# Mixing products of both heads of a pair in one go of sixty, scaled by one instruction; the next batch's latents moved

**Profile.** One profiled execution on the slowest core, in us unless ns is written; L12 is line 12 of the kernel. 1 busy time (PEld: TensorE's weight loads), 2 busy tenths in 40 slices (PEclk: granted clock), 3 DMA queues, 4 the chain that ended last, 5 costly groups with the idle time before them and its releaser, 6 DMA issues.

```text
span 1000.6 us, 26278 instructions
## 1 busy us (share of the span) xinstructions
PE 955.4 (95%) x9099; PEld 855.5 (86%) x9099; DVE 858.9 (86%) x2316; ACT 777.1 (78%) x2209; POOL 555.5 (56%) x745
## 2 busy tenths in 40 slices
PE   5999999996999999999999999999999999999986
PEld 4888888895788899898989888988899898889875
DVE  5978787755689989998899999899989989999995
ACT  3544455433899889998999899899989988998883
POOL 3324243212787469648945975696489559844400
PEclk9999999996999999999999999999999999999999
DMA  9676666502267867896787687768867786877783
GB/s 309 205 225 192 199 192 183 155 22 74 46 114 137 165 132 133 144 179 110 144 146 162 111 157 162 141 127 151 164 123 143 146 162 113 152 127 141 143 154 82
DMA packets 400531, 146.82 MB, mean 147 GB/s; under 512 B 342672, under 2 KB 394256, under 8 KB 400400
## 3 DMA queue, kind: packets, MB, share of 16 engines
q1 hardware_dynamic: 399488, 144.75, 68.3%
q10 hardware_dynamic: 912, 0.39, 0.1%
HBM read 45.75 MB, written 16.78 MB: 62 GB/s over the span
## 4 chain that ended last, share of the span: by engine, by line
PE 64%; DVE 7%; issue 3%; ACT 2%; POOL 1%; POOLq 0%; DVEq 0%
PE bank L1097 22%; PE bank L1129 14%; PE bank L1201 10%; PE bank L1184 8%; PE bank L1135 5%; PE bank L1165 2%; DVE probs L1046 2%; DVE split L1077 2%; PE bank L1145 2%; ACT probs L982 1%; DVE mt_l L1019 0%; PE bank L1115 0%; DVE neg_max L1046 0%; DVE mixed L1063 0%; ACT q_tok L958 0%
## 5 line engine op out<-in xcount | busy, mean ns | idle before, releaser
L982 ACT ACTIVATE probs<-probs,neg_max 128x128 f32<-128x128 f32 (+3 forms) x512 | 292.8, 572 | 21.3 <-DVE neg_max L1046 19.0
L1046 DVE CUSTOM_DVE_ANT_0 probs<-bank,mask 128x128 f32<-128x128 f32 (+3 forms) x512 | 248.4, 486 | 60.1 <-PE bank L1097 50.5
L1077 DVE SCALAR_TENSOR_TENSOR split<-probs,split 128x768 f16<-128x768 f32 x252 | 249.0, 988 | 0.0
L801 POOL TENSOR_TENSOR q_turn<-q_tok,cos 128x256 f32<-128x256 f32 x124 | 113.4, 915 | 175.6 <-ACT q_tok L958 160.0
L991 ACT ACTIVATE split<-probs 128x768 f16<-128x768 f32 x252 | 187.6, 744 | 0.0
L1097 PE MATMUL bank<-keyt_h,qt_h 128*128 128x256 f32 (+2 forms) x384 | 146.6, 382 | 11.9 <-DVE neg_max L1046 8.7
L807 POOL TENSOR_TENSOR q_tok<-q_turn 128x256 f32<-128x256 f32 x124 | 129.7, 1046 | 9.7
L1201 PE MATMUL bank<-lat,turned 128*128 128x64 f16 x3840 | 134.2, 193 | 0.7 <-issue 0.6
L1097 PE MATMUL bank<-keyt_h,qt_l 128*128 128x256 f32 (+2 forms) x384 | 129.6, 337 | 0.0
L1097 PE MATMUL bank<-keyt_l,qt_h 128*128 128x256 f32 (+2 forms) x384 | 129.1, 336 | 0.0
L457 ACT ACTIVATE gelu<-bank,b1t 128x512 f32<-128x512 f32 x64 | 44.1, 689 | 108.0 <-PE bank L628 108.0
(11 more groups left out here) (136 smaller groups left out, 2469.9 us busy)
## 6 DMA issues: line engine op xcount, KB each, us to landing
w_in<-in_L_ffn_w SPq DMA_DIRECT2D x16, 1024.0 KB, 7.5
xs<-xt_scratch SPq DMA_DIRECT2D x28, 256.0 KB, 3.2
x_in<-in_L_attn_hidden_states SPq DMA_DIRECT2D x8, 512.0 KB, 5.1
xt_scratch<-xt_h SPq DMA_DIRECT2D x8, 512.0 KB, 5.5
xt_scratch<-xt_l SPq DMA_DIRECT2D x8, 512.0 KB, 6.4
z_scratch<-z SPq DMA_DIRECT2D x16, 256.0 KB, 3.7
gate<-z_scratch SPq DMA_DIRECT2D x16, 256.0 KB, 3.3
aside<-in_L_attn_hidden_states SPq DMA_DIRECT2D x16, 256.0 KB, 3.3
```

The source lines that it names most:

```text
L801: engine.tensor_tensor(q_turn[:, 0], tok, cos[:, t, :].unsqueeze(1).to_broadcast([P, GH, ROPE]), ALU.mult)
L982: act.activation(span, span, ACT.Exp, scale=-1.0, bias=neg_max[:, t:t + 1], accum_out=sums[:, h % 2, t:t + 1]).then_inc(s_probs, 1)
L1046: dve.tensor_tensor_reduce(out=probs[:, h % 2, home(t)], in0=score_bank[s % 2][:, 0:N], in1=mask[:, SEQ - N:SEQ], scale=-SCALE, scalar=-NE ...
L1077: dve.scalar_tensor_tensor(split[:, h % 2, 1, cols], probs[:, h % 2, cols], P_SCALE, split[:, h % 2, 0, cols], ALU.mult, ALU.subtract).the ...
```

**Old kernel.**

| what | value |
|---|---|
| median of 3 runs | 1000.57 us (1000.28 to 1002.07) |
| the profiled execution, its own time | 1002.41 us |
| its span in the trace | 1000.6 us |
| PE busy over the span | 955.4 us, 95% |
| DVE busy | 858.9 us, 86% |
| ACT busy | 777.1 us, 78% |
| POOL busy | 555.5 us, 56% |
| PE busy in 290 to 899 us, seven stretches of 87 us | 86.1 to 86.3 us of each |
| DVE busy in the same stretches | 78.8 to 80.9 us of each |
| granted PE clock in them | 1.00 |
| scaling of mixed values, DVE L1063 | 128 times, 419 ns the median |
| PEld L1097 waiting for DVE neg_max, 290 to 985 us | 20.7 us, 58 times |
| DVE probs L1046 waiting for PE L1097, 290 to 985 us | 46.0 us, 54 times |

**Computes.**

```python
q = rmsnorm(xn @ q_a_w.T, q_a_ln_w) @ q_b_w.T          # 16 heads of 128 + 64 (rotated)
c_kv, k_rope = split(xn @ kv_a_w.T)                     # 64 latents, 64 rotated
kv = rmsnorm(c_kv, kv_a_ln_w) @ kv_b_w.T                # 16 heads of k_nope 128, v 128
scores = causal(q_full @ k_full.T * SCALING)            # 512 x 512 for each head
attn = softmax(scores)
s = (attn @ v).reshape(B, S, NH * D_V) @ o_w.T
out = x + s * silu(ffn(xn))
```

**Change tried.** The mixing of both heads of a pair is now made in the step of the odd head (step 1 of 8), 60 matmuls in a row into the two halves of the bank; before, each head's 30 were made in its own step (5 and 1 of 8). DVE scales both heads by one instruction of 512 columns, in step 2 of 8, instead of two of 256. The latents of the next batch move from steps 9, 17, 25, 33 to 13, 21, 29, 37 of 64 (from step 1 to step 5 of 8), the last flip from 41 to 43, and the transposed query latents (`qlt_h`, `qlt_l`) get a second buffer. The number of matmuls is the same.

```diff
--- before.py
+++ after.py
@@ -58,7 +58,7 @@
 LAG_H, LAG_L = (4, 5), (6, 7)
 
 MIXED_TURN, PROJECT = 20, 24
-LATENT_STEPS, FLIP_STEPS = (9, 17, 25, 33), (21, 29, 37, 41)
+LATENT_STEPS, FLIP_STEPS = (13, 21, 29, 37), (21, 29, 37, 43)
 
 LAG_Q = 2
 TANH_STEP, GATE_STEPS, OUT_STEPS = 44, (46, 50), (17, 18)
@@ -672,8 +672,8 @@
     keys = sb("keys", [P, 2, HW])
     values = sb("values", [P, 2, KV_LORA])
     turn = sb("turn", [P, 2, 2, ROPE])
-    qlt_h = sb("qlt_h", [P, 2, SEQ], FP32R)
-    qlt_l = sb("qlt_l", [P, SEQ], FP32R)
+    qlt_h = sb("qlt_h", [P, 2, 2, SEQ], FP32R)
+    qlt_l = sb("qlt_l", [P, 2, SEQ], FP32R)
     keyt_h = sb("keyt_h", [P, 2, SEQ], FP32R)
     keyt_l = sb("keyt_l", [P, 2, SEQ], FP32R)
 
@@ -949,7 +949,7 @@
                                          scale=float(KV_LORA) ** -0.5, accum_out=mean_sq[:, at % 2, 1:2])
                 elif kind == "flip":
                     cols = slice(at * P, (at + 1) * P)
-                    act.copy(qlt_h[:, :, cols], ps[:, 0:2 * P].rearrange("p (a c) -> p a c", a=2))
+                    act.copy(qlt_h[:, b % 2, :, cols], ps[:, 0:2 * P].rearrange("p (a c) -> p a c", a=2))
                     if at == 0:
                         act.copy(keyt_f[:, b % 2, :], ps[:, 2 * P:3 * P])
                     ins = act.copy(keyt_h[:, b % 2, cols], ps[:, 2 * P:3 * P])
@@ -1002,9 +1002,9 @@
                 dve.wait_ge(s_work_hi, n + 1)
                 if kind == "flip":
                     cols = slice(at * P, (at + 1) * P)
-                    dve.tensor_tensor(qlt_l[:, cols], ps[:, 0:P], fp(qlt_h[:, 0, cols]), ALU.subtract)
-                    dve.tensor_tensor(qlt_h[64:P, 1, cols], ps[64:P, P:2 * P], fp(qlt_h[64:P, 1, cols]),
-                                      ALU.subtract)
+                    dve.tensor_tensor(qlt_l[:, b % 2, cols], ps[:, 0:P], fp(qlt_h[:, b % 2, 0, cols]), ALU.subtract)
+                    dve.tensor_tensor(qlt_h[64:P, b % 2, 1, cols], ps[64:P, P:2 * P],
+                                      fp(qlt_h[64:P, b % 2, 1, cols]), ALU.subtract)
                     ins = dve.tensor_tensor(keyt_l[:, b % 2, cols], ps[:, 2 * P:3 * P],
                                             fp(keyt_h[:, b % 2, cols]), ALU.subtract)
                 elif kind == "queryT":
@@ -1056,14 +1056,14 @@
                         if jobs[n][0] == "latent":
                             scale_queries(dve, *jobs[n][1:])
                 h = head_at(s, MIX + 1)
-                if h is not None:
+                if h is not None and h % 2:
+
                     dve.wait_ge(s_mix, 4 + h + 1)
                     dve.wait_ge(s_inv, h + 1)
-                    pair, half = h // 2 % 2, h % 2
-                    dve.tensor_tensor(mixed[:, pair, :, half * KV_LORA:(half + 1) * KV_LORA],
-                                      mix_bank[:, 0:TILES * KV_LORA].rearrange("p (t c) -> p t c", c=KV_LORA),
-                                      inv_sums[:, h % 4, :].unsqueeze(2).to_broadcast([P, TILES, KV_LORA]),
-                                      ALU.mult).then_inc(s_mix_free, 1)
+                    dve.tensor_tensor(mixed[:, h // 2 % 2, :, :].rearrange("p t (h c) -> p h t c", h=2),
+                                      mix_bank[:, :].rearrange("p (h t c) -> p h t c", h=2, t=TILES),
+                                      inv_sums[:, h % 4 - 1:h % 4 + 1, :].unsqueeze(3)
+                                      .to_broadcast([P, 2, TILES, KV_LORA]), ALU.mult).then_inc(s_mix_free, 2)
                 for part, cols in enumerate(PARTS):
                     h = head_at(s, LAG_L[part])
                     if h is not None and h >= BY_DMA and part == 1:
@@ -1122,9 +1122,9 @@
                         pe.wait_ge(*left(number["flip", b, t]))
                     rows, cols = slice(t * P, (t + 1) * P), slice(g * GW, (g + 1) * GW)
                     wq_h, wq_l = keep["wq_h"], keep["wq_l"]
-                    pairs = ((qlt_h[:, 0, rows], wq_h[:, 0, cols]), (qlt_h[:, 0, rows], wq_l[:, 0, cols]),
-                             (qlt_l[:, rows], wq_h[:, 0, cols]),
-                             (qlt_h[:, 1, rows], wq_h[:, 1, cols]), (qlt_h[:, 1, rows], wq_l[:, 1, cols]))
+                    q_h, q_l = qlt_h[:, b % 2, :, rows], qlt_l[:, b % 2, rows]
+                    pairs = ((q_h[:, 0], wq_h[:, 0, cols]), (q_h[:, 0], wq_l[:, 0, cols]), (q_l, wq_h[:, 0, cols]),
+                             (q_h[:, 1], wq_h[:, 1, cols]), (q_h[:, 1], wq_l[:, 1, cols]))
                     for i, (a, w) in enumerate(pairs):
                         ins = pe.matmul(ps[:, :], a, w, start=(i == 0), stop=(i == len(pairs) - 1))
                 elif kind == "queryT":
@@ -1186,22 +1186,24 @@
                                                 stop=(j == PAIRS - 1 and t % 2 == 1 and low == 1))
                             if j == PAIRS - 1 and t % 2 == 1 and low:
                                 ins.then_inc(s_projected, 1)
-                h = head_at(s, MIX)
-                if h is not None:
-                    if h < BY_DMA:
-                        pe.wait_ge(s_hi_turned[h % 2], 16 + 16 * (h // 2 + 1))
-                        pe.wait_ge(s_lo_turned[h % 2], 16 + 16 * (h // 2 + 1))
-                    else:
-                        pe.wait_ge(*left(number["probsT", h, len(BLOCKS) - 1]))
-                    pe.wait_ge(s_mix_free, h + 1)
-                    for t in range(TILES):
-                        for k in range(t + 1):
-                            row = h // HEADS % 2 * TILES + k
-                            for i, (part, of) in enumerate(((0, 0), (0, 1), (1, 0))):
-                                ins = pe.matmul(mix_bank[:, t * KV_LORA:(t + 1) * KV_LORA],
-                                                turned[:, h % 4, part * SPAN + START[t] + k, :], lat[:, row, of, :],
-                                                start=(k == 0 and i == 0), stop=(k == t and i == 2))
-                    ins.then_inc(s_mix, 1)
+                odd = head_at(s, MIX)
+                if odd is not None and odd % 2:
+                    pe.wait_ge(s_mix_free, odd)
+                    for h in (odd - 1, odd):
+                        if h < BY_DMA:
+                            pe.wait_ge(s_hi_turned[h % 2], 16 + 16 * (h // 2 + 1))
+                            pe.wait_ge(s_lo_turned[h % 2], 16 + 16 * (h // 2 + 1))
+                        else:
+                            pe.wait_ge(*left(number["probsT", h, len(BLOCKS) - 1]))
+                        for t in range(TILES):
+                            to = (h % 2 * TILES + t) * KV_LORA
+                            for k in range(t + 1):
+                                row = h // HEADS % 2 * TILES + k
+                                for i, (part, of) in enumerate(((0, 0), (0, 1), (1, 0))):
+                                    ins = pe.matmul(mix_bank[:, to:to + KV_LORA],
+                                                    turned[:, h % 4, part * SPAN + START[t] + k, :], lat[:, row, of, :],
+                                                    start=(k == 0 and i == 0), stop=(k == t and i == 2))
+                        ins.then_inc(s_mix, 1)
                 for n in at_step[s]:
                     make(n)
```

**Effect.** The edit cost 5.8% of the run time.

The changed kernel takes 1058.67 us (median of 4 runs, 1058.3 to 1058.84) where the kernel before takes 1000.82 us (4 runs, 1000.28 to 1002.07): a ratio of 1.0576, 95% interval 1.0557 to 1.0594. It is 58 us slower; the profiled span grew from 1000.6 to 1056.9 us.

A forecast was written before the change was run, and what follows sets the result against it. The prediction took a PE-DVE ring, closing once a pair of heads, as the bound; 34 us from pairs without latents plus 6 us from pairs with latents made 40 us more, hence 1040 us, range 1022 to 1053.

The forecast's parts named there:

- The direction: Whole kernel: slower by over 0.2%, chance 0.92; within 0.2%, 0.03; faster by over 0.2%, 0.05.
- the ring: PE and DVE waiting on each other once a pair of heads: 4.20 + 0.27 + 6.62 + 0.89 = 11.98 us, 1.16 more.
- Pairs without latents: Of the 36 pairs without latents, some 31 lose 1.16 us less a little each: 34 us.
- the last batch: Its last few pairs have no queries; their ring was taken as slack, so they were left out of the loss.
- The 0.89 us of products: The even head's mixing, moved from step 5 to step 1, adds 0.89 us to PE's leg, ahead of DVE's awaited scores.
- The 0.27 us for the longer scaling: Scaling 512 columns instead of 256 takes about 0.69 instead of 0.42 us; 0.27 of that falls into DVE's leg.
- Pairs with latents: 28 pairs whose latents now fill steps 3 to 5, where PE would idle: about 0.2 us lost each, 6 us.
- The way to the other side: DVE's work sets the period; single scaling saves 0.15 us a pair, 10 us over 64 pairs: 991 us; faster, chance 0.05.

**Why the prediction missed, point by point.**

**The main cause.** The change made the kernel 58 us slower, and 51 us come from one thing (the joined scaling added about 11 and the moved latents took 5 back): the thirty products of the even head were moved from step 5 to step 1 of 8. With only the two scalings joined the kernel took 1013.33 us (ratio 1.0116); with the even head's products moved to step 1 on top of that, and the latents still in their old steps, 1065.1 us (1.063); with the latents moved too, which is the whole change, 1058.67 us (1.0576). PE and DVE are tied in a ring that closes once a pair of heads: DVE's maximum of step 2, its scaling and low halves and its maximum of step 4 take 4.2 us before PE may write the scores of step 6; then PE's work up to the scores of the next step 2 took 6.62 us, for which DVE waits. The products in step 5 ran beside DVE's 4.2 us. In step 1 they stand in the other leg, and nothing takes their place beside DVE: pairs without latents went from 10.82 to 11.76 us, with PE idle 0.95 us before the scores of step 6. The counter-test: with the same sixty products in step 5, the single scaling behind them, three of the four latents in step 1 and the first three flips in step 7, the kernel took 1003.97 us (ratio 1.0016). With latents and flips left in step 5, as the change has them, it took 1032.87 us (1.0311), since a second ring, half a pair later, then held both. It is the place that costs, not making sixty products in a go.

**The direction and the ring: right.** The prediction said that PE, busy 86.1 us of every 87, was not alone the limit, and that the ring would lengthen. It did. By the busy shares alone (PE 95%, the same work after) nothing should have changed. The Trainium skill (Perfetto Trace Analysis, Identifying the Most-Contended Engine) says that matmul busy share is no good measure of how close TensorE is to its limit, since matmuls are pipelined. The traces here agree: in the stretch from 560 to 652 us PE was busy 91.1 of 92 us before and 86.3 of 92 after, a loss of 5% where the time of a batch grew by 7%.

**The size: 1040 us with a range to 1053 was forecast, 1058.67 came.** The forecast had two terms; the end was left out.
1. *Pairs without latents: 31 times 1.16 us, a little less, 34 us.* Measured: 3.8 us a batch in the four pairs without a latent, 27 us in seven batches, and 4.3 us in the last batch, 31 us. The 0.89 us of products held. The 0.27 us for the longer scaling was too much: DVE's leg grew by only 0.06 us (4.20 to 4.26). Before, DVE had to wait for PE's scores of step 3: the last of them ran from 616.77 to 617.16 us and the maximum began at 617.20, though the low half ahead of it (0.95 us from 616.15) had ended at 617.10:
```profile
616.77 0.39 PE L1097 MATMUL bank<-keyt_h,qt_l 128*128 128x512 f32 x1
```
```profile
617.20 0.69 DVE L1046 CUSTOM_DVE_ANT_0 probs<-bank,mask 128x512 f32<-128x512 f32 x1
```
So it began 1.05 us behind the start of that low half. In the changed kernel it began 0.86 us behind it (652.52 and 653.38). The longer scaling filled a wait. That the total of this term came so near is in part luck: 1.16 us a pair was 0.2 too much, and the 4.3 us of the last batch, whose rings were taken for slack, made up for it.
2. *Pairs with latents: 28 times 0.2 us, 6 us.* This is the step that failed. The prediction let the latents fill the gap beside DVE's leg, so that only 0.2 us a pair was lost, and left out what comes with them. Only the pair with a latent and no flip behaved so (0.28 us more). In the three pairs where a latent and a flip share a step the loss was 0.81, 0.82 and 0.90 us: the flip waits for a bank that DVE frees 0.5 us after its maximum of step 4, and then stands itself ahead of the scores of step 6, so both enter the ring. Together 2.8 us a batch, 20 us. With those three flips moved two steps later the kernel took 1048.15 us instead of 1058.67, and the last of these pairs 12.09 instead of 12.65 us.
3. *The end: no term, nothing.* Measured: 5.5 us. The last two heads' products can't be made one after the other any more while other work runs, and PE did the last sixty at a granted clock of 0.57 on average, in 3.07 instead of 1.77 us. That was read from the two traces and not tested by a run of its own.

31 + 20 + 5.5 = 56 us is the growth of the span, 56.3 us.

**The way to the other side** (DVE's work and not the ring sets the period, and the single scaling saves 10 us) did not happen. The single scaling alone cost 11 us: DVE idled anyway where the second scaling was saved, ahead of step 2.

**What stays open.** The single scaling costs only 0.06 us in a pair without latents, yet 0.3 to 0.6 us in three others. In the pair with the first latent DVE's leg became the tight one (4.26 us for 3.94, and PE waits 0.28 us for it). In those with the last flip and with the second gate a DVE instruction that began just after a POOL rotation took 0.54 us longer (the gate 1.23 us for 0.69, as in the changed kernel: 1.22); what lengthens it was not tested. The latents, flips and second buffer alone cost 8 us (1009.35, ratio 1.0082). Seven waits of a query for the last flip, now two steps later, explain about 1 us of it, by the length of their pairs (11.85 us for 11.70); the rest is not explained.

**What to carry to other kernels.**

When two in-order engines hand buffers back and forth, look for the ring: follow one engine's wait to the other's instruction, and on until it returns, and add up both legs. In this kernel 0.89 us of work moved out of one leg into the other lengthened that leg by 0.88 us a pair though no engine had more to do; beside the partner's leg the same work had cost nothing, as long as it fitted there. Before moving a job into a gap, check which buffer it takes in turn and who frees that last; and look for the mirror ring, which becomes tight when the first one is relieved.

**What was not expected of the hardware.**

PE's clock fell at the end: the granted clock was 1.00 in 1034 to 1038 us and 0.57 in 1043 to 1047 us of the changed kernel, after waits of 2.10 and 0.68 us and sparse work between them. Sixty products of 128x64 then took 3.07 us instead of 1.77. In the kernel before, with thirty products between the last two projections, it was 1.00 in 987 to 992 us, after waits of 1.84 and 0.61 us. In the changed kernel the granted clock was still 1.00 in the wait of 2.10 us (1037.2 to 1039.3 us) and 0.68 on average in the 0.9 us behind it. What makes the difference between the two kernels was not tested.
